# Attention scores over four banks, and TensorE's steps issued in pairs

**Profile.** How to read it: one execution, slowest core, us unless ns; L and a number is a source line. 1 busy time by engine, 2 the same in 40 slices (tenths; PEclk the granted TensorE clock), 3 DMA queues, 4 the chain that set the end, 5 groups by cost and what they waited for, 6 DMA issues and landing times. The chain is left out here.

```text
span 1441.5 us, 22751 instructions; the slowest of 8 cores (1428.1 to 1441.5 us)
## 1 busy us (share of the span) xinstructions
PE 1248.0 (87%) x7758; PEld 746.8 (52%) x7758; DVE 950.5 (66%) x2032; ACT 634.0 (44%) x880; POOL 701.4 (49%) x731
## 2 busy tenths in 40 slices
PE   4757688999998897899999899899999898976886
PEld 2323344554446774455444487644554446864446
DVE  3854657769953667666897354767579863656864
ACT  3337645545443433554454443354445443413342
POOL 0002257556574353755766624367456564324551
PEclk9979889999999999999999998877899999996999
DMA  4001130000000222100000022120000000213001
GB/s 125 1 0 45 27 87 24 11 21 16 9 23 23 78 77 74 31 16 9 23 16 1 23 67 83 57 60 24 14 18 16 9 23 23 77 55 103 15 1 48
DMA packets 56929, 52.36 MB, mean 36 GB/s; under 512 B 10960, under 2 KB 45936, under 8 KB 56816
## 3 DMA queue, kind: packets, MB, share of 16 engines
q1 hardware_dynamic: 56816, 50.91, 12.8%
HBM read 32.58 MB, written 0.13 MB: 23 GB/s over the span
## 5 line engine op out<-in xcount | busy, mean ns | idle before, releaser
L1008 ACT ACTIVATE probs<-banks 128x768 f32<-128x768 f32 (+1 forms) x192 | 186.0, 969 | 215.5 <-PE banks L1080 198.9
L811 DVE TENSOR_TENSOR prob_sum<-prob_sum,probs 128x384 f32<-128x384 f32 (+1 forms) x192 | 192.3, 1001 | 62.0 <-POOL probs L925 42.0
L937 POOL TENSOR_TENSOR prob_sum<-prob_sum,probs 128x384 f32<-128x384 f32 (+1 forms) x192 | 223.7, 1165 | 5.1 <-POOL prob_sum L937 4.9
L1100 PE MATMUL banks<-probs,values 128*64 128x512 f32 (+3 forms) x960 | 191.8, 497 | 0.0
L508 DVE TENSOR_REDUCE earlier<-banks 128x1 f32<-128x512 f32 x192 | 123.2, 682 | 66.3 <-PE banks L716 66.2
L944 POOL TENSOR_TENSOR mixed<-mixed,recip 128x512 f32<-128x512 f32 x48 | 62.8, 1308 | 175.8 <-ACT recip L613 175.8
L716 PE MATMUL banks<-kh,qh 64*128 64x512 f32 (+3 forms) x576 | 124.1, 399 | 25.8 <-DVE maxima L510 17.6
L1080 PE MATMUL banks<-qh,kh 64*128 64x512 f32 (+2 forms) x576 | 115.1, 415 | 31.1 <-ACT probs L1008 20.8
L925 POOL TENSOR_SCALAR_AFFINE_SELECT probs<-probs 128x256 f32<-128x256 f32 x168 | 87.7, 535 | 87.3 <-ACT probs L1008 82.4
L510 DVE CUSTOM_DVE_ANT_0 unused<-banks,causal 128x128 bf16<-128x128 f32 (+1 forms) x192 | 86.2, 485 | 66.2 <-PE banks L716 63.6
L459 POOL TENSOR_TENSOR swapped<-swapped,sin 128x512 f32<-128x512 f32 x64 | 90.2, 1410 | 71.2 <-DMA swapped<-raw 71.2
(11 more groups left out here) (270 smaller groups left out, 2443.4 us busy)
## 6 DMA issues: line engine op xcount, KB each, us to landing
swapped<-raw SPq DMA_DIRECT2D x272, 64.0 KB, 2.0
wgu<-in_wg_dram SPq DMA_DIRECT2D x56, 128.0 KB, 2.1
wgu<-in_wu_dram SPq DMA_DIRECT2D x56, 128.0 KB, 2.3
wd<-in_wd_dram SPq DMA_DIRECT2D x56, 128.0 KB, 2.4
wq<-in_wq_pairs_dram SPq DMA_DIRECT2D x4, 512.0 KB, 3.6
wo<-in_wo_pairs_dram SPq DMA_DIRECT2D x4, 512.0 KB, 3.5
shift_row<-maxrow SPq DMA_DIRECT2D x104, 2.0 KB
mixed<-in_x_dram SPq DMA_DIRECT2D x1, 512.0 KB, 4.5
```

Of the source, the lines that this page charges most:

```text
L811: dve.tensor_tensor(to, to, m.probs[s % PROBS][:, 0, column:column + HALF - q0], ALU.add).then_inc(m.s_add_v, 1)
L937: pool.tensor_tensor(to, to, m.probs[s % PROBS][:, 1, column:column + HALF - q0], ALU.add).then_inc(m.s_add_p, 1)
L1008: act.activation(to[:, :, q0:HALF], scores.rearrange("p (i q) -> p i q", i=2)[:, :, q0:HALF], ACT.Exp, scale=1.0 / math.sqrt(HD)).then_inc ...
L1100: mm = pe.matmul(heads[i * HD:(i + 1) * HD, q0:HALF], m.values[k_slot(kh)][:, (kt + x) % 4, g * HD:(g + 1) * HD], probs[:, i, column:colum ...
```

**Old kernel.**

- median: 1451.11 us
- profiled execution: 1444.05 us, span of its slowest core 1441.5 us
- PE busy: 1248.0 us (87%)
- DVE busy: 950.5 us (66%)
- ACT, POOL busy: 634.0 us (44%), 701.4 us (49%)
- L1008 ACT exponential of the scores, x192: 969 ns
- L508 and L510 DVE, row maxima, x192 each row: 682 ns; 485 and 544 ns
- L811 DVE addition of denominators, x192: 1001 ns
- L1080 PE, first term of the scores; others: 415 ns; 351 to 353 ns

**Computes.**

```python
for l in range(L):                       # L=4, 1024 tokens, 16 heads of 64, 4 key heads
    h = _rms(x, ln1_w[l])
    q, k, v = rope(h @ wq), rope(h @ wk), h @ wv
    scores = jnp.einsum('bhqd,bhkd->bhqk', q, k) / jnp.sqrt(HD) + causal_bias
    attn = jax.nn.softmax(scores, axis=-1)
    out = jnp.einsum('bhqk,bhkd->bhqd', attn, v)
    x = clip(x + out @ wo); x = clip(x + _moe(_rms(x, ln2_w[l])))
```

**Change tried.** The scores alternate between two pairs of banks: the old one (0, 1) for odd steps and for the last four, and a new one (3, 4) for the others. A score waits for the exponential of the score that used the same pair before it. The units keep banks 5, 6 and 7. TensorE issues two steps together: score with coarse units, the next score with coarse units, both mixes, then what is left of the units. `in_parts` orders the units of two steps accordingly, for all engines.

```diff
-UNIT_BANKS, LATE_BANKS = (3, 4, 5, 6, 7), (2, 3, 1)
+UNIT_BANKS, LATE_BANKS = (5, 6, 7), (2, 3, 1)
...
+def in_first_banks(s):
+
+    return s % 2 == 1 or s >= ALONE_FROM
+
+
+def score_before(s):
+
+    return next((k for k in range(s - 1, -1, -1) if in_first_banks(k) == in_first_banks(s)), None)
+
+
+def score_banks(m, s):
+    return m.pair_bank[0] if in_first_banks(s) else m.even_bank
...
+ALONE_FROM = STEP_COUNT - 4
...
+def in_parts(units):
+
+
+    rows, rest = [u for u in units if u[0] == "coarse"], [u for u in units if u[0] != "coarse"]
+    at = next((n for n, u in enumerate(units) if u[0] == "maxima"), len(units))
+    after = [u for u in rows if units.index(u) > at]
+    rows = [u for u in rows if u not in after]
+    if not after and len(rows) > 2:
+        after = rows[-(len(rows) // 3):]
+        rows = rows[:-(len(rows) // 3)]
+    half = (len(rows) + 1) // 2
+    return (rows[:half], []), (rows[half:], rest + after)
...
-    return [(units[:(len(units) + 1) // 2], units[(len(units) + 1) // 2:]) for units in at]
+    return [part for s in range(0, STEP_COUNT, 2) for part in in_parts(at[s] + at[s + 1])]
...
-    used, held, banks, before, last = [6, 7, 5, 4, 2, 3, 1], None, [], [], {}
+    used, held, banks, before, last = [6, 7, 5, 2, 3, 1], None, [], [], {}
...
-                if s:
-
-                    pe.wait_ge(m.s_probs, s)
+                scores = score_banks(m, s)
+                if score_before(s) is not None:
+
+                    pe.wait_ge(m.s_probs, score_before(s) + 1)
...
-            for s in range(STEP_COUNT + MIX_LAG - 1):
-                if s < STEP_COUNT:
+            for first in range(0, STEP_COUNT, 2):
+                for s in (first, first + 1):
                     score(s)
-                for n in units_at(s, 0):
+                    for n in units_at(s, 0):
+                        tensor_unit(pe, m, plan, n)
+                for s in (first, first + 1):
+                    if s >= MIX_LAG:
+                        mix(s - MIX_LAG)
+                for n in units_at(first + 1, 1):
                     tensor_unit(pe, m, plan, n)
-                if s >= MIX_LAG:
-                    mix(s - MIX_LAG)
-                for n in units_at(s, 1):
-                    tensor_unit(pe, m, plan, n)
+            mix(STEP_COUNT - 2)
...
                 if i:
                     pe.wait_ge(m.s_silu, i)
                 else:
-                    for k in (4, 5):
-                        released(pe, m, plan, *plan.last[k])
+                    pe.wait_ge(m.s_probs, ALONE_FROM)
+                    released(pe, m, plan, *plan.last[5])
...
+        m.even_bank = banks[:, 3:5, :].rearrange("p k n -> p (k n)")
```

More of the change, by code:

```diff
@@ L763, in layer_block @@
 def layer_block(nc, m, d, layer):
-    scores, heads = m.pair_bank[0], m.bank[2]
+    heads = m.bank[2]
     last = layer == LAYERS - 2
@@ L1007, in exponentials @@
                 act.wait_ge(m.s_scores, s + 1)
-                act.activation(to[:, :, q0:HALF], scores.rearrange("p (i q) -> p i q", i=2)[:, :, q0:HALF], ACT.Exp,
+                act.activation(to[:, :, q0:HALF], score_banks(m, s).rearrange("p (i q) -> p i q", i=2)[:, :, q0:HALF], ACT.Exp,
                                scale=1.0 / math.sqrt(HD)).then_inc(m.s_probs, 1)
```

**Predicted.** The prediction took TensorE to bound the attention of the three layers, with VectorE close behind in each second half. Its terms summed as 1451 - 18 - 22 + 18 = 1429 us, with 1400 to 1460 us for 8 in 10.

**After the run.** The kernel now needs 6.2% more time.

The kernel with the change takes 1538.8 us (median of 4 runs), the one before 1450.7 us beside it. The ratio is 1.0615 [1.0586, 1.0644]: 6% slower, some 89 us, where 1.5% faster was forecast.

What follows compares the result with a forecast made beforehand.

Steps and rivals of the forecast that it cites:

- the third term of the sum: Row-maximum products on three banks, not five, wait for VectorE, and its additions for later mixes: 6 us a layer, 18 us added.
- the two savings of the sum: On TensorE in attention: 18 us less waiting of scores for the exponential and 22 us from fewer changes of product shape.
- The first term: TensorE's scores: a second pair of banks removes nearly all of the 20.8 us wait for the exponential, 18 us saved.
- The second term: TensorE's products in attention: about 75 fewer shape changes a layer at 0.1 us each, 7.5 us a layer, 22 us saved.
- The strongest way to the other side: Three unit banks meet a full VectorE; 120 groups each stall some 0.5 us beyond savings, about 1470 us; over 2% slower: 0.15.

**Why the prediction was wrong.**

**The main cause**, the largest single term of the 89 us, is the shortage of banks. The change takes two of the five banks away from the units to give them to the scores, and that alone makes the kernel 3.7% slower: with the units on three banks, and order and scores as before, it took 1497.1 us, 1.0374 [1.0346, 1.0402] of the kernel before. A coarse unit needs two banks at once, one for each head. With five, one unit can be filled while the two banks of another are being read; with three, the second head must wait until a bank of an earlier unit is back. In the trace the second head started over 0.1 us behind the first in 29 of 288 units with five banks and in 93 with three. These distances add up to 31 and 82 us, and 51 us more is about what the kernel lost. In the whole change they are 105 us. The idle time of TensorE ahead of these products went from 25.8 to 54.2 us with three banks, and to 95.3 us in the whole change; it shows only part of the cost, as a late second head waits in part while the first one's product runs. The Trainium skill (TensorEngine Tiling (Array Packing), Gotcha 1: PSUM Pressure) says that different row tiles write to different banks. These kernels are written so, each head's product having a bank of its own in every unit; no run here puts two heads into one bank.

**The step that failed was the third term of the sum**, the charge for having three banks: 18 us, or 6 a layer. Three banks alone measured 54 us (3.74% of 1444), three times as much, and the two savings of the sum, 40 us, did not appear in the time. The prediction read the old waits on VectorE (17.6 us in 10 waits) as the size of the problem. But a wait that is small with five banks says nothing of how near the fifth is to being needed; how long a unit holds its banks would have. A bank of a coarse unit is held for the product, until VectorE's turn comes, and for one or two reads of 0.5 to 0.7 us. With the reads cut to 64 columns (0.22 to 0.28 us), three banks cost 1.95% in place of 3.74%, so about half goes with the reading. The other half was not taken apart. The likely rest is the turn: VectorE's additions stand ahead in its queue, and ScalarE's logarithm of the denominators holds one of the three banks (5.8 us of waits with five banks, 16.3 with three, both with short reads).

The prediction also took the attention of a layer for some 215 us; in the trace it is 258 to 267. No term of the sum used it.

**The first term, 18 us saved on the exponential, was right as a wait and wrong as time.** The scores' wait for the exponential fell from 20.8 us to 6.6 us in the change. Half of it goes without a second pair: with three unit banks alone it was 9.8 us. With four score banks beside the three, in the old order, it was 0.4 us, and that kernel took 1.0360 [1.0309, 1.0411] of the kernel before, the same as three banks without the second pair within the intervals. Most of the wait was paid at the next coarse unit instead: the idle time ahead of these rose from 54.2 to 62.2 us. The order of one engine's queue decides that: TensorE came earlier to a unit whose banks came back no earlier.

**The second term, 22 us saved on changes of shape, was right in kind and undersized in number, and was outweighed.** Counted in the trace, TensorE changes between products of 64 rows, of 64 columns and of full size 215 times in a layer's attention before and 112 times after; some 75 changes spared were forecast, 103 were. At the 0.1 us that each cost before (0.33 us between starts in place of 0.23) this would be 31 us in three layers. The Trainium skill says that a change of tiling mode drains TensorE (TensorEngine Tiling (Array Packing), Key Properties); the 0.1 us of the trace go with that. But the kernel with each mix put back behind its score has 190 changes a layer, 78 more than the change, and is faster: 1505.7 us against 1538.8. Sparing the changes by pairing the mixes cost more than it spared.

**What pairs of mixes cost was named and not priced.** The prediction said that VectorE's addition of a head's second step can wait for a mix issued later, and had it inside the 18 us. It is a cause of its own: with the mixes unpaired the ratio is 1.0461 [1.0399, 1.0522], with them paired 1.0615 [1.0586, 1.0644], 1.5% or 22 us. By the median core of a die it is some 36 us (1491 to 1492 us unpaired, 1526 to 1528 paired). VectorE's waits for a mix go with it: 9.4 us unpaired, 41.8 us paired. A third kernel that issued some of the second mixes later still had 53.2 us of them and took 1545.8 us (1.0728), though it removed nearly all of the 18.6 us in which TensorE itself had waited for ScalarE's copy of the accumulator. So TensorE's visible wait for that copy was not what cost time. That VectorE's waits for the delayed mix are the way in which it does is likely and not shown: no run changed them alone.

**The strongest way to the other side was the right one, too small.** It had TensorE stall some 0.5 us more per pair of steps than is spared, to 1470 us, with VectorE full. Taken by its words, 120 times 0.5 us beyond what is spared gives 1511 us; 1470 comes out only if the 40 us of savings are taken off as well. The stalls came, but VectorE is not full in them: in the late part of a layer's attention, where it had been busy for 18.98 us of 20 beside 19.42 of TensorE, it has 15.27 beside 16.70 in the kernel with the change. Two engines that hand three banks to and fro in fixed orders both had idle time there, and their busy shares before gave no bound.

**What stays open.** The 89 us are 54 for the three banks, nothing for the second pair, 22 for the paired mixes, and a rest of about 14 for the units regrouped over two steps (1.0360 to 1.0461, intervals that overlap). The last was not isolated further. By the medians of the dies in the profiled executions (1434 and 1435 us before, 1480 and 1482 with three banks, 1473 and 1477 with the second pair, 1492 and 1491 with the units regrouped, 1528 and 1526 with all) the same terms are about 46, 6 saved, 17 and 36 us. The banks are the largest term by either account, but by the second the new order as a whole costs no less than they do. Part of all these terms is the granted clock, below. The order was measured with three unit banks only; five can't be had beside four score banks and the accumulator's one, and the new order with one pair of score banks and five for the units was not run. What it costs without the shortage is open.

**What to carry to other kernels.**

Before a second buffer is given to one consumer, count the banks of the one that loses them: a unit that takes two at a time has hardly a second one in flight with three. Price that by how long a bank is held, the reader's queue included, not by the waits that the larger ring shows. A wait removed at one point of an in-order engine is time gained only if the next point in its order is ready earlier as well, and an issue order that spares one engine's switches must be checked for who waits on the delayed result.

**What the runs showed of the hardware.**

The granted clock fell together with the waits. Means by die, after:

```profile
die 0 (median of its cores): 1528.2 us, clock 0.921
die 1 (median of its cores): 1526.3 us, clock 0.918
```

They were 0.947 and 0.941 before. A stretch of 30 us after, in which TensorE waits often:

```profile
640.00:650.00 10.00, 7.86 (x43) 3.99 (x39) 3.96 (x10) 3.64 (x5) 6.44 (x7) 0.80 0.00 0
650.00:660.00 10.00, 8.44 (x49) 5.60 (x49) 6.98 (x18) 3.83 (x8) 4.04 (x6) 0.66 0.11 28
660.00:670.00 10.00, 8.67 (x44) 4.53 (x44) 6.17 (x18) 1.20 (x2) 4.13 (x5) 0.72 0.00 0
```

Here TensorE has 1.2 GHz in part of the time and 2.4 GHz in the rest, and its busy share hides idle time, since products at 1.2 GHz last longer: the last term of the scores took 372 ns in the mean after and 353 before. Time at full clock that was not granted went, on die 0, from 5.3% of 1434 us, 76 us, to 7.9% of 1528 us, 121 us. Those 45 us are an estimate of the most that the clock adds, as TensorE was not streaming all the while; how much of the 89 us it is was not separated. With three banks alone, in the old order, the clocks were 0.940 and 0.937, and the same sum for die 0 gives 89 us, 13 more than before, of the 54 that this kernel lost. So the clock is the smaller part of the bank shortage, and its larger fall came with the new order.
